# Unread matmuls between TensorE's own, in the prologue, step 0 and the start of step 1 of a fused attention and feed-forward kernel

## The chip, the core and the metric

The kernel runs on one core of one Trainium2 chip. The metric is the device time of one execution in microseconds (us); the number given for a kernel is the median of several runs. Engines are named as in the profile: PE (TensorE matmuls), PEld (its weight loads), DVE (VectorE), ACT (ScalarE), POOL (GpSimd) and SP (SyncE, which issues nearly all transfers).

## What is computed

The input X has 16 batches of 256 rows of 128 values. Per batch:

```
Xn = (X - mean) / sqrt(var + 1e-5)
Q, K, V, G = split(Xn @ W_in.T + b_in)            # 16 heads of 8 values each
sq   = |q|^2 + |k|^2 - 2 q.k                      # for each head, 256 x 256
W    = (1e-4 + sqrt(max(sq, 0))) ** -2, rows divided by (1e-4 + their sum)
A    = W @ V
x    = layernorm(X + X + (G * A) @ W_out.T + b_out)
x    = layernorm(x + int8_quantised(x) @ int8_quantised(rhs) * scales)
```

## The kernel before

The 16 batches go through in pairs, one pair to a step, with eight steps (s = 0 to 7) behind a prologue. Inside a step the parts of one batch are numbered b = 0 and b = 1. Each engine has its own list of work, written out by hand in a function `step(s)` of its block; the order on each engine is that of the text, and semaphores tie the engines together. Nothing is planned at run time.

One batch goes through these stages, the names being those of the code:

- `x_transpose` (PE, L728): the normalised rows are transposed into PSUM tile `pm`. ACT copies them out to `xnT` (`evict_xT`, L324).
- `project_qk` (PE, L740): four float32 matmuls of 128x256 (L745) and two short bias matmuls (L746) make Q and K in `pm`. ACT squares them and copies them to `rest` (`qk_evict`, L588, lines 594 and 595).
- `head_sums` (PE, L749, matmuls at L755): the sums of squares per head. DVE copies them behind Q and K in `rest` (`evict_head_sums`, L1007, the copy at L1012).
- `project_vg` (PE, L759, matmuls at L765 and L766): V and the gates G, copied out by `evict_vg` (L304) on ACT or DVE.
- `split` (POOL, L505, lines 510, 513 and 516; for the very first batch DVE's `split_first_batch`, L1014): Q, K and the sums are split into three bf16 parts.
- `send` and `fetch` (SP, L369 and L383): the parts go to DRAM, and come back laid out as `qop` and `kop`, the operands of the distances (the transfers of `fetch` are issued at L390). The first batch is fetched in two halves.
- `distances` (PE, L769, matmuls at L785): per pair of heads four bf16 matmuls with 78 rows, 128x256 each, into one of two PSUM tiles `sq_ps[0]` and `sq_ps[1]`; pair p + 2 waits until DVE has read pair p.
- `clamp` (DVE, L1022, line 1031) reads them out to `wts`; `ln` (L626) and `sig` (L631) on ACT work on 4096 columns at a time with a table load whenever the function changes; `square(c)` (POOL, L488, line 493) ends it.
- `weigh` (PE, L790, matmuls at L808): the weights times V, one step later, and then the rest of attention and the feed-forward in PSUM tile `fm`, from step 2 on.

While step s computes the distances of its pair, it also projects the pair of step s + 1. In step 1 PE's list begins with `distances(1, 0, 0, 2)`, `x_transpose(2, 0)`, `project_qk(2, 0)`. POOL also normalises later input in step 0 (`normalise_ahead`, L495, line 497).

The prologue of PE starts with four transposes of the input weights and then takes both batches of step 0 through the stages above. Between the two it transposes `W_out` and `rhs` into `fm`, and after `project_qk(0, 1)` the quantised `rhs` and its scales, also into `fm`. DVE, in this order: the biases, the statistics of the first pair, the weights' layout (`w_ok`), statistics of 20 input tiles (L1227, `EARLY`), `evict_head_sums(0, 0)`, `split_first_batch`, the scale and quantisation of `rhs` from `fm` (L1275 to L1284), statistics and variance of the remaining input tiles (L1227, L1233, L1235), `evict_head_sums(0, 1)`, the clearing of `av_ps`, the scales of the later input (`rstd_ok`), and the copies of `rhs` from `fm`, which end with `rhs_ok` (L1294).

Of the kernel before, what the change touches and what calls it, by code (L numbers as in the profile page):

```python
# [35 lines left out]
PART = 128  # L36
# [44 lines left out]
def attention_block(nc, X, W_in, b_in, W_out, b_out, rhs, out):  # L81
# [9 lines left out]
    with ctx:  # L91
# [35 lines left out]
        identb = sb("identb", [PART, PART], BF16)  # L127
# [50 lines left out]
        sq_ps = [pb(f"sq_ps{i}", [PART, PAIR]) for i in range(2)]  # L178
        av_ps = pb("av_ps", [PART, CH, T])
        pm = pb("pm", [PART, 512])  # L180
        fm = pb("fm", [PART, 512])
# [33 lines left out]
        for b, (av, sums, ps) in enumerate(((av_ps[:, :, :], avs[:, :, :], pm), (  # L215
# [16 lines left out]
        wr_tr, wr_ok, rhs_ok, rq_tr, av_zero = (  # L232
            sem("wr_tr"), sem("wr_ok"), sem("rhs_ok"), sem("rq_tr"), sem("av_zero"))
# [39 lines left out]
        def all_steps(step):  # L273

            for s in range(NG):
                step(s)
# [447 lines left out]
        def _(pe):  # L724
            def tr(dst, src, idn):
                return nc.tensor.transpose(dst, src, idn)  # L726

            def x_transpose(t, b):  # L728
                g = t * GB + b
                if t < FILL:  # L730
                    pe.wait_ge(xn_ok, g + 1)
                else:
                    pe.wait_ge(x_in[b], 16 * t)
                if not is_first(g):
                    pe.wait_ge(vg_ev, g)
                for n in range(TT):
                    last = tr(pm[:, n * PART:(n + 1) * PART], xn[b][:, n, :], ident[:, :])
                last.then_inc(xT_mm, 1)

            def project_qk(t, b):  # L740
                g = t * GB + b
                pe.wait_ge(xT_ev, g + 1)
                for side in range(2):
                    a = pm_qk[:, side, :]
                    nc.tensor.matmul(a, w_qk[:, side, :], xnT[:, :], start=True, stop=False)  # L745
                    last = nc.tensor.matmul(a, bias[:, side * D:(side + 1) * D], ones[:, :], start=False, stop=True)  # L746
                last.then_inc(qk_mm, 1)

            def head_sums(t, b):  # L749
                g = t * GB + b  # L750
                pe.wait_ge(values_ok, g + 1)
                if is_first(g):
                    pe.wait_ge(sel_ok, 1)
                for side in range(2):
                    last = nc.tensor.matmul(pm[32 * side:32 * side + H, 0:T], head_sel[:, side, :], squares[:, side, :],  # L755
                                            start=True, stop=True)
                last.then_inc(sums_mm, 1)
# [11 lines left out]
            def distances(t, b, p0, p1):  # L769
                for p in range(p0, p1):  # L770
                    i = t * (GB * PAIRS) + b * PAIRS + p
                    if isinstance(t, int) and t == 0 and b == 0:
                        if p == 0:
                            pe.wait_ge(op_half, 16 * READS)
                        if p == PAIRS // 2:
                            pe.wait_ge(op_in[b], 16 * READS)
                    elif p == 0:
                        pe.wait_ge(op_in[b], 16 * READS * (t + 1))
                    if not (isinstance(i, int) and i < 2):
                        pe.wait_ge(sq_ok, i - 1)  # L780
                    for hh in range(2):
                        h = 2 * p + hh
                        for n in range(TT):
                            c = (hh * TT + n) * T
                            last = nc.tensor.matmul(sq_ps[p % 2][:, c:c + T],  # L785
                                                    kop[b][:, h * T + n * PART:h * T + (n + 1) * PART],
                                                    qop[b][:, h * T:(h + 1) * T], start=True, stop=True)
                    last.then_inc(sq_mm, 1)
# [65 lines left out]
            def step(s):  # L854
                p = s + 1 < NG
                part_1, part_2 = (F_MAIN[s % 2], F_MAIN[1 - s % 2])
                if s == 0:
                    x_transpose(s + 1, 0)
                    distances(s, 0, 0, 3)
                    project_qk(s + 1, 0)  # L860
                    distances(s, 0, 3, 4)
                    head_sums(s + 1, 0)
                    distances(s, 0, 4, 6)
                    project_vg(s + 1, 0)
                    distances(s, 0, 6, 8)
                    distances(s, 1, 0, 1)
                    x_transpose(s + 1, 1)
                    distances(s, 1, 1, 2)
                    project_qk(s + 1, 1)
                    distances(s, 1, 2, 5)  # L870
                    head_sums(s + 1, 1)
                    distances(s, 1, 5, 8)
                    project_vg(s + 1, 1)
                elif s == 1:
                    distances(s, 0, 0, 2)
                    x_transpose(s + 1, 0)
                    project_qk(s + 1, 0)
                    distances(s, 0, 2, 4)
                    head_sums(s + 1, 0)
                    distances(s, 0, 4, 5)  # L880
                    weigh(s - 1, 0, 0, 2, A_MAIN[0])
                    distances(s, 0, 5, 8)
                    project_vg(s + 1, 0)
                    distances(s, 1, 0, 1)
                    weigh(s - 1, 0, 2, 4, A_MAIN[0])
                    x_transpose(s + 1, 1)
                    distances(s, 1, 1, 4)
                    tokens_first(s - 1, 0, A_MAIN[0])
                    distances(s, 1, 4, 6)
                    project_qk(s + 1, 1)  # L890
                    distances(s, 1, 6, 8)
                    head_sums(s + 1, 1)
                    project_vg(s + 1, 1)
                else:
                    distances(s, 0, 0, 2)
                    weigh(s - 2, 1, 0, 2, A_MAIN[1])
                    distances(s, 0, 2, 4)
                    if p:
                        x_transpose(s + 1, 0)
                    weigh(s - 2, 1, 2, 4, A_MAIN[1])  # L900
                    distances(s, 0, 4, 6)
                    if s >= 3:
                        q_transpose(s - 3, part_2)
                    if p:
                        project_qk(s + 1, 0)
                    distances(s, 0, 6, 8)
                    tokens_first(s - 2, 1, A_MAIN[1])
                    if p:
                        head_sums(s + 1, 0)
                    if s >= 3:  # L910
                        feed_forward(s - 3, part_2)
                    distances(s, 1, 0, 2)
                    if p:
                        project_vg(s + 1, 0)
                    o_transpose(s - 2, part_1)
                    distances(s, 1, 2, 3)
                    weigh(s - 1, 0, 0, 2, A_MAIN[0])
                    if p:
                        x_transpose(s + 1, 1)
                    weigh(s - 1, 0, 2, 4, A_MAIN[0])  # L920
                    if p:
                        project_qk(s + 1, 1)
                    distances(s, 1, 3, 5)
                    tokens_first(s - 1, 0, A_MAIN[0])
                    distances(s, 1, 5, 6)
                    if p:
                        head_sums(s + 1, 1)
                    project_out(s - 2, part_1)
                    distances(s, 1, 6, 8)
                    if p:  # L930
                        project_vg(s + 1, 1)
# [3 lines left out]
            for c in range(4):  # L935
                last = tr(pm[:, c * PART:(c + 1) * PART], wload[:, c, :], ident[:, :])
            last.then_inc(w_tr, 1)
            pe.wait_ge(w_ok, 1)
            x_transpose(0, 0)
            pe.wait_ge(bias_in, 16)  # L940
            project_qk(0, 0)
            head_sums(0, 0)
            project_vg(0, 0)

            pe.wait_ge(wo_in, 16)
            tr(fm[:, 0:D], wo_load[:, :], ident[:, :])
            pe.wait_ge(rhs_in, 16)
            tr(fm[:, D:2 * D], rhs_sb[:, :], ident[:, :]).then_inc(wr_tr, 1)
            x_transpose(0, 1)
            project_qk(0, 1)  # L950

            pe.wait_ge(wr_ok, 2)
            tr(fm[:, 2 * D:3 * D], rhs_r[:, :], ident[:, :])
            tr(fm[:, 3 * D:4 * D], rhs_bc[:, :], ident[:, :]).then_inc(rq_tr, 1)
            head_sums(0, 1)
            project_vg(0, 1)
            all_steps(step)
            weigh(NG - 2, 1, 0, 2, A_MAIN[1])
            weigh(NG - 2, 1, 2, 4, A_MAIN[1])
# [447 lines left out]
```

## Time and profile before

| what | us |
|---|---|
| median of 3 runs | 394.61 |
| lowest and highest of them | 390.9 and 395.27 |
| time of the profiled execution | 393.13 |
| its span, first to last instruction | 391.2 |
| busy in the span: PE, DVE, ACT, POOL | 299.2, 302.2, 316.8, 316.3 |

The profile is that of one execution. Starts and durations are in microseconds from the start of the span. In lines of the timeline, "[a <-X]" tells for how long the engine had been idle and what ended that. The duration of a matmul in the profile includes its way through the array; matmuls that follow each other overlap.

### The profile page before, as it was taken

The numbers are of one execution on the slowest core, as the hardware profiler recorded it, in microseconds if no ns is written. First come the engines' busy times: TensorE is split into PE (matmuls) and PEld (weight loads), VectorE is DVE, ScalarE is ACT, GpSimd is POOL, SyncE is SP. The second block draws the span as 40 slices with busy tenths as digits, with TensorE's granted clock in tenths as the row PEclk, the third lists the DMA queues.
The fourth block names the chain that finished last, engine by engine and source line by source line (L and its number), as shares of the span: only waits on it lengthen the run. The fifth ranks groups of instructions, "written<-read, shape, count | busy, mean of one in ns | idle before, by whom it ended". The sixth has DMA issues, their size and how long they took to land.

```text
span 391.2 us, 6014 instructions
## 1 busy us (share of the span) xinstructions
PE 299.2 (76%) x2216; PEld 159.2 (41%) x2216; DVE 302.2 (77%) x691; ACT 316.8 (81%) x234; POOL 316.3 (81%) x165
## 2 busy tenths in 40 slices
PE   1487989985987978988878877869798778639850
PEld 0133444443343544544434534444445344424430
DVE  6585567567586689968995799659958996896986
ACT  1322789999978898799999999998889999996603
POOL 5408999999897999789999999999889986493400
PEclk9999999999597997898999999987979958957965
DMA  7233567738551825065516651585146560000001
GB/s 208 74 113 95 165 204 228 206 84 191 129 138 54 223 89 152 3 189 162 151 39 178 177 147 39 160 186 143 52 137 148 149 163 2 27 28 0 10 19 54
DMA packets 35510, 46.13 MB, mean 118 GB/s; under 512 B 2719, under 2 KB 27555, under 8 KB 33104
## 3 DMA queue, kind: packets, MB, share of 16 engines
q1 hardware_dynamic: 34954, 45.50, 42.1%
q8 instruction: 17, 0.28, 0.3%
q10 hardware_dynamic: 528, 0.26, 0.2%
q14 instruction: 11, 0.09, 0.1%
HBM read 30.54 MB, written 15.20 MB: 117 GB/s over the span
## 4 chain that ended last, share of the span: by engine, by line
DVE 23%; PE 22%; POOL 21%; ACT 12%; DMA 9%; issue 8%; SPq 4%; ACTq 0%; DVEq 0%
POOL wts L493 13%; DVE wts L1031 7%; DMA kop<-parts 7%; PE av_ps L808 6%; ACT wts L634 5%; SPq L390 3%; PE sq_ps L785 3%; POOL rest L513 3%; POOL parts_sb L516 3%; POOL parts_sb L510 3%; PE pm L745 2%; ACT wts L629 2%; DMA sums<-parts_sb 2%; DVE y L1084 2%; PE fm L837 2%
## 5 line engine op out<-in xcount | busy, mean ns | idle before, releaser
L493 POOL TENSOR_TENSOR wts<-wts 128x2048 f32<-128x2048 f32 x59 | 211.7, 3614 | 17.8 <-ACT wts L634 17.8
L1031 DVE TENSOR_SCALAR wts<-sq_ps 128x1024 f32<-128x1024 f32 x128 | 150.9, 1213 | 31.0 <-PE sq_ps L785 30.5
L629 ACT ACTIVATE wts<-wts 128x4096 f32<-128x4096 f32 x32 | 114.8, 3612 | 8.5 <-DVE wts L1031 8.4
L634 ACT ACTIVATE wts<-wts 128x4096 f32<-128x4096 f32 x32 | 114.8, 3617 | 0.1
L785 PE MATMUL sq_ps<-qop,kop 78*128 78x256 bf16 x512 | 86.1, 314 | 25.9 <-DVE wts L1031 14.3
L808 PE MATMUL av_ps<-wts,vg 128*9 128x256 f32 x960 | 70.4, 444 | 4.3 <-DVE wts L1102 2.7
L785 PEld LDWEIGHTS sq_ps<-qop,kop 78*128 78x128 bf16 x512 | 49.3, 109 | 58.5 <-DVE wts L1031 25.1
L808 PEld LDWEIGHTS av_ps<-wts,vg 128*9 128x9 f32 x960 | 26.0, 101 | 39.3 <-issue 21.5
L510 POOL CAST parts_sb<-rest 128x768 bf16<-128x768 f32 x30 | 24.7, 825 | 21.1 <-DVE rest L1012 20.1
L299 DVE COPY avs<-av_ps 128x1024 f32<-128x1024 f32 x14 | 17.1, 1218 | 22.9 <-PE av_ps L808 22.9
L765 PE MATMUL pm<-w_vg,xnT 128*128 128x256 f32 x64 | 27.2, 515 | 3.1 <-DVE rest L1012 3.1
L745 PE MATMUL pm<-xnT,w_qk 128*128 128x256 f32 x64 | 27.9, 526 | 1.5 <-ACT xnT L296 1.5
L513 POOL TENSOR_TENSOR rest<-rest,parts_sb 128x768 f32<-128x768 f32 x15 | 24.7, 1647 | 1.2
L516 POOL TENSOR_TENSOR parts_sb<-rest,parts_sb 128x768 bf16<-128x768 f32 x15 | 24.7, 1645 | 1.2
L726 PE MATMUL av_ps<-ident,avs 128*128 128x128 f32 x120 | 18.6, 306 | 7.8 <-DVE avs L299 7.2
L726 PE MATMUL pm<-ident,xin 128*128 128x128 f32 x32 | 8.0, 341 | 15.8 <-ACT xin L578 7.6
L594 ACT ACTIVATE squares<-pm 128x512 f32<-128x512 f32 x16 | 9.4, 587 | 13.2 <-PE pm L746 13.2
L726 PEld LDWEIGHTS av_ps<-ident,avs 128*128 128x128 f32 x120 | 15.5, 158 | 10.6 <-DVE avs L299 9.6
L497 POOL TENSOR_SCALAR wts<-wts,mv,std 128x128 f32<-128x128 f32 x24 | 18.7, 800 | 0.0
L755 PE MATMUL pm<-squares,head_sel 128*16 128x256 f32 x64 | 12.4, 473 | 7.6 <-ACT rest L595 7.6
L296 ACT ACTIVATE vg_stage<-pm 128x128 f32<-128x128 f32 (+1 forms) x30 | 7.1, 310 | 10.4 <-PE pm L766 10.4
L765 PEld LDWEIGHTS pm<-w_vg,xnT 128*128 128x128 f32 x64 | 11.7, 229 | 9.4 <-DVE rest L1012 6.6
(166 smaller groups left out, 384.4 us busy)
## 6 DMA issues: line engine op xcount, KB each, us to landing
qop<-parts SPq DMA_DIRECT2D x15, 576.0 KB
kop<-parts SPq DMA_DIRECT2D x45, 192.0 KB
parts<-parts_sb SPq DMA_DIRECT2D x32, 192.0 KB, 2.3
vg<-vg_stage SPq DMA_DIRECT2D x16, 272.0 KB, 2.2
vg<-vg SPq DMA_DIRECT2D x8, 544.0 KB, 8.4
xres<-in_L_attn_X SPq DMA_DIRECT2D x8, 256.0 KB, 3.0
out<-z SPq DMA_DIRECT2D x7, 256.0 KB, 2.3
xin<-xn SPq DMA_DIRECT2D x12, 128.0 KB, 7.0
```

The lines of the kernel that those rows point to most:

```text
L493: nc.gpsimd.tensor_tensor(a, a, a, ALU.mult).then_inc(w_pool, 1)
L510: nc.gpsimd.tensor_copy(parts[:, l, :], rest[:, :]).then_inc(split_step, 1)
L513: nc.gpsimd.tensor_tensor(rest[:, :], rest[:, :], parts[:, l, :], ALU.subtract).then_inc(split_step, 1)
L516: nc.gpsimd.tensor_tensor(parts[:, l + 1, :], rest[:, :], parts[:, l, :], ALU.subtract).then_inc(split_ok, 1)
L629: nc.scalar.activation(a, a, ACT.Ln, scale=LN_SCALE).then_inc(ln_ok, 1)
L634: nc.scalar.activation(a, a, ACT.Sigmoid, scale=-0.5, bias=SIG_BIAS).then_inc(sig_ok, 1)
L726: return nc.tensor.transpose(dst, src, idn)
L745: nc.tensor.matmul(a, w_qk[:, side, :], xnT[:, :], start=True, stop=False)
L765: nc.tensor.matmul(a, xnT[:, n * PART:(n + 1) * PART], wv, start=True, stop=False)
L785: last = nc.tensor.matmul(sq_ps[p % 2][:, c:c + T], kop[b][:, h * T + n * PART:h * T + (n + 1) * PART], qop[b][:, h * T:(h + 1) * T], star ...
L808: last = nc.tensor.matmul(w.av[32 * j:32 * j + VW, c, :], vg[u][:, b * TT + kt, h * VW:(h + 1) * VW], wts[u][:, at:at + T], start=(kt == 0 ...
L1031: nc.vector.tensor_scalar(wts[u][:, at:at + PAIR], sq_ps[p % 2][:, :], SQ_FLOOR, None, ALU.max).then_inc(sq_ok, 1)
```

## The change

A new helper of PE, `keep_busy(n, to)`, issues n bf16 matmuls with the 128x128 identity `identb` as the weights and the same identity four times side by side as the moving operand (512 columns), into the first 512 columns of `fm`, or of another PSUM tile. Nothing reads what they write. The calls: in the prologue 48 such matmuls into `sq_ps[1]`, 24 of them between the transposes of the weights and the wait for `w_ok`; in step 0 13 calls with two each, into `fm`; in step 1 three calls with two each, into `fm`. At the start of step 0, after `x_transpose(1, 0)`, PE also waits for `rhs_ok`, since `fm` must have been read. Some calls of `distances` are split in two so that a call of `keep_busy` fits in between; their order is not changed.

```diff
+            def keep_busy(n, to=None):
+
+                moving = identb[:, :].unsqueeze(1).to_broadcast([PART, 4, PART])
+                dst = (fm if to is None else to)[:, 0:4 * PART].rearrange("p (r n) -> p r n", r=4)
+                for _ in range(n):
+                    nc.tensor.matmul(dst, identb[:, :], moving, start=True, stop=True)
+
                 if s == 0:
                     x_transpose(s + 1, 0)
-                    distances(s, 0, 0, 3)
+                    pe.wait_ge(rhs_ok, 1)
+                    distances(s, 0, 0, 1)
+                    keep_busy(2)
+                    distances(s, 0, 1, 3)
                     project_qk(s + 1, 0)
+                    keep_busy(2)
                     distances(s, 0, 3, 4)
+                    keep_busy(2)
                     head_sums(s + 1, 0)
-                    distances(s, 0, 4, 6)
+                    distances(s, 0, 4, 5)
+                    keep_busy(2)
+                    distances(s, 0, 5, 6)
                     project_vg(s + 1, 0)
-                    distances(s, 0, 6, 8)
+                    keep_busy(2)
+                    distances(s, 0, 6, 7)
+                    keep_busy(2)
+                    distances(s, 0, 7, 8)
+                    keep_busy(2)
                     distances(s, 1, 0, 1)
                     x_transpose(s + 1, 1)
+                    keep_busy(2)
                     distances(s, 1, 1, 2)
                     project_qk(s + 1, 1)
-                    distances(s, 1, 2, 5)
+                    keep_busy(2)
+                    distances(s, 1, 2, 3)
+                    keep_busy(2)
+                    distances(s, 1, 3, 5)
                     head_sums(s + 1, 1)
-                    distances(s, 1, 5, 8)
+                    keep_busy(2)
+                    distances(s, 1, 5, 6)
+                    keep_busy(2)
+                    distances(s, 1, 6, 8)
                     project_vg(s + 1, 1)
+                    keep_busy(2)
                 elif s == 1:
-                    distances(s, 0, 0, 2)
+                    distances(s, 0, 0, 1)
+                    keep_busy(2)
+                    distances(s, 0, 1, 2)
                     x_transpose(s + 1, 0)
                     project_qk(s + 1, 0)
+                    keep_busy(2)
                     distances(s, 0, 2, 4)
+                    keep_busy(2)
                     head_sums(s + 1, 0)
...
             last.then_inc(w_tr, 1)
+            keep_busy(24, sq_ps[1])
             pe.wait_ge(w_ok, 1)
             x_transpose(0, 0)
+            keep_busy(2, sq_ps[1])
             pe.wait_ge(bias_in, 16)
             project_qk(0, 0)
+            keep_busy(4, sq_ps[1])
             head_sums(0, 0)
+            keep_busy(2, sq_ps[1])
             project_vg(0, 0)
+            keep_busy(2, sq_ps[1])
...
             x_transpose(0, 1)
+            keep_busy(2, sq_ps[1])
             project_qk(0, 1)
+            keep_busy(4, sq_ps[1])
...
             tr(fm[:, 3 * D:4 * D], rhs_bc[:, :], ident[:, :]).then_inc(rq_tr, 1)
+            keep_busy(4, sq_ps[1])
             head_sums(0, 1)
+            keep_busy(2, sq_ps[1])
             project_vg(0, 1)
+            keep_busy(2, sq_ps[1])
```

## Rows read from the trace of the kernel before

**Rows 1.** Page, part 2: granted clock in 40 slices of the span, tenths of full speed

```profile
PEclk9999999999597997898999999987979958957965
```

**Rows 2.** Groups of PE instructions, forms apart, in 12 to 80 us: busy, mean ns | idle

```profile
L785 PE MATMUL sq_ps<-qop,kop 78*128 78x256 bf16 x84 | 20.5, 417 | 3.4 <-DMA kop<-parts 2.0 <-DVE wts L1031 1.4
L745 PE MATMUL pm<-xnT,w_qk 128*128 128x256 f32 x20 | 11.9, 697 | 1.5 <-ACT xnT L296 1.5
...
L755 PE MATMUL pm<-squares,head_sel 128*16 128x256 f32 x20 | 5.2, 622 | 1.9 <-ACT rest L595 1.9
```

**Rows 3.** The same view in 81 to 94 us

```profile
L745 PE MATMUL pm<-xnT,w_qk 128*128 128x256 f32 x4 | 1.3, 405 | 0.0
```

**Rows 4.** Timeline of PE, the first two runs of `weigh`: start, duration, operation

```profile
76.79 3.60 PE L808 MATMUL av_ps<-wts,vg 128*9 128x256 f32 x32
...
84.94 1.92 PE L808 MATMUL av_ps<-wts,vg 128*9 128x256 f32 x32
```

**Rows 5.** Stretches of 10 us: busy PE, PEld, DVE, ACT, POOL; PEclk; DMA; GB/s

```profile
60.00:70.00 10.00, 9.12 (x34) 4.33 (x32) 8.04 (x11) 9.96 (x6) 9.77 (x9) 1.00 0.80 256
...
90.00:100.00 10.00, 6.28 (x37) 3.44 (x35) 6.62 (x12) 9.97 (x7) 8.85 (x4) 0.88 0.87 181
```

**Rows 6.** Waits in 0 to 130 us: total us, times, longest us

```profile
POOL parts_sb L510 <- DVE rest L1012: 17.4, 3, 15.7
```

**Rows 7.** Timeline, 0 to 35 us: start, duration, operation [idle before, what ended it]

```profile
3.75 1.09 PE L726 MATMUL pm<-ident,wts 128*128 128x128 f32 x4 [3.75 <-DMA wts<-in_L_attn_W_in]
...
12.46 0.66 PE L726 MATMUL pm<-ident,xin 128*128 128x128 f32 x2 [7.62 <-ACT xin L578]
...
13.23 3.96 DVE L1227 BATCH_NORM_STATS2 wts<-wts 128x6 f32<-128x128 f32 x20 [1.88 <-DMA wts<-in_L_attn_X]
13.66 0.50 PEld L745 LDWEIGHTS pm<-xnT,w_qk 128*128 128x128 f32 x2 [0.94 <-DMA bias<-wts]
...
17.85 1.04 PE L755 MATMUL pm<-squares,head_sel 128*16 128x256 f32 x4 [1.18 <-ACT rest L595]
19.01 0.42 DVE L1012 COPY rest<-pm 48x256 f32<-48x256 f32 x1 [1.81 <-PE pm L755]
...
23.15 0.29 DVE L1275 TENSOR_SCALAR w_out<-fm 128x128 f32<-128x128 f32 x1 [0.55 <-PE fm L726]
...
28.65 0.18 DVE L1235 TENSOR_SCALAR mv<-mv 128x28 f32<-128x28 f32 x1
...
28.79 1.04 PE L755 MATMUL pm<-squares,head_sel 128*16 128x256 f32 x4 [0.56 <-ACT rest L595]
...
29.88 0.42 DVE L1012 COPY rest<-pm 48x256 f32<-48x256 f32 x1 [1.05 <-PE pm L755]
...
30.36 0.82 POOL L510 CAST parts_sb<-rest 128x768 bf16<-128x768 f32 x1 [15.70 <-DVE rest L1012]
...
33.07 0.27 DVE L1294 COPY rhs_b<-fm 128x128 f32<-128x128 f32 x1
```

**Rows 8.** Timeline of PE, 35 to 70 us

```profile
35.47 1.92 PE L785 MATMUL sq_ps<-qop,kop 78*128 78x256 bf16 x8
...
43.93 1.89 PE L785 MATMUL sq_ps<-qop,kop 78*128 78x256 bf16 x8 [0.18 <-DMA kop<-parts]
...
52.12 1.03 PE L785 MATMUL sq_ps<-qop,kop 78*128 78x256 bf16 x4 [1.83 <-DMA kop<-parts]
...
68.95 0.64 PE L726 MATMUL pm<-ident,xin 128*128 128x128 f32 x2
```

**Rows 9.** Timeline of ACT, steps 0 to 2

```profile
53.62 0.38 ACT L296 ACTIVATE xnT<-pm 128x256 f32<-128x256 f32 x1 [1.10 <-PE pm L726]
...
69.67 0.37 ACT L296 ACTIVATE xnT<-pm 128x256 f32<-128x256 f32 x1
...
110.70 3.62 ACT L629 ACTIVATE wts<-wts 128x4096 f32<-128x4096 f32 x1 [0.93 <-DVE wts L1031]
...
117.21 3.62 ACT L629 ACTIVATE wts<-wts 128x4096 f32<-128x4096 f32 x1 [1.92 <-DVE wts L1031]
```

## The prediction

> **What bounds the kernel now.** I read the row of the granted clock first, then the groups of PE's instructions in two stretches, then busy time by stretches, then the waits, and last the timeline of each engine up to 100 us.
>
> The row of the granted clock shows full speed in the first ten slices [rows 1]. The durations say otherwise: the reader is to see that a matmul of L745 takes 697 ns in 12 to 80 us [rows 2] and 405 ns in 81 to 94 us [rows 3], and that the 32 matmuls of the first `weigh` take 3.60 us at 76.79 and the same 32 take 1.92 us at 84.94 [rows 4]. So PE runs at 1.2 GHz from the start to about 80 us and at 2.4 GHz from there; a page that shows full clock before its first change is not to be taken at its word. This is what the change can win: everything that PE does in the first 80 us could take about half as long.
>
> What that is worth depends on who waits for PE. In 60 to 70 us ACT is busy 9.96 of 10 us and POOL 9.77, and ACT still 9.97 in 90 to 100 us [rows 5]. POOL's one long wait is 15.7 us, for the sums of the prologue's second batch; its two other waits of that kind in 130 us make 1.7 us [rows 6]. From 30.36 us, where `split(1)` begins [rows 7], POOL works with hardly a break to 98 us. So a faster PE inside steps 0 and 1 finds two full engines, and the time can only come out of the prologue: what counts is how much earlier POOL's `split(1)` starts, and how much earlier ACT gets past 53.62 us, where it waited 1.10 us for a transpose behind the second operand transfer [rows 8, 9]. That transfer hangs on `split(1)` through SP.
>
> **The cost of one added matmul.** The trace has none of 128x512 in bf16. The nearest row is L785 with 256 columns: eight take 1.89 us and four 1.03 us [rows 8], so 0.215 us each, and 0.43 us for 512 columns at the low clock; by the ratio of [rows 4] 0.23 us at the high one. From above it is bounded by the float32 matmul of L745, 0.70 us [rows 2], from below by half of 0.43 us. I take 0.43 and 0.23, since the form is that of L785 twice as wide.
>
> **The 24 at the start.** They begin at 3.75 + 1.09 = 4.84 us [rows 7], where PE was idle for 7.62 us. All at the low clock they end at 4.84 + 24 x 0.43 = 15.2, all at the high one at 10.4. I take the rise to come halfway: 4.84 + 12 x 0.43 + 12 x 0.23 = 12.8 against the 12.46 at which `x_transpose(0, 0)` began. These 0.3 us cost nothing, since `project_qk(0, 0)` could not start before the bias had landed at 13.66 [rows 7]; the transpose at the high clock and ACT's copy end at about 13.6.
>
> Does the clock rise at all? PE was busy 9.12 of 10 us in 60 to 70 us, and its matmuls there still ran at 1.2 GHz [rows 2, 5]; it rose only behind the 3.60 us of `weigh` [rows 4], the one stretch with wide float32 matmuls packed back to back. The Trainium skill says in "TensorE: Matmul & The Clock Gate", section "What's actually happening", that throttled is the default and that activity releases it. On that rule alone the 24 matmuls release it and the sum is the forecast below; on the busy row alone nothing that looks busy need release it and the sum is that of the second rival. I side with release, because the added matmuls come like those of `weigh`, with nothing between them.
>
> **First batch.** At the high clock `project_qk` saves 4 x (11.9/20 - 1.3/4) = 1.1 us on its float32 part [rows 2, 3] and about 0.3 on the bias part, `head_sums` half of 1.04 us. So its sums could be ready 1.9 us earlier than 19.01. DVE allows less: its 20 statistics run from 13.23 to 17.19 ahead of the copy [rows 7]. The copy moves from 19.01 to 17.2: 1.8 us.
>
> **Second batch.** PE needed 19.01 to 29.83 for it. It saves 1.4 (`project_vg`) + 1.4 (`project_qk`) + 0.5 + 0.7 (four transposes), and loses about 1.0 because the two calls of four around the transposes of `rhs` (8 x 0.23 + 0.35 = 2.2 us) are longer than ACT's 1.18 us between `project_qk` and `head_sums`. That is 7.8 us in place of 10.8. DVE again allows less: from its first copy at 19.01 to the end of the variance at 28.83 it has its own list, 9.8 us with one wait of 0.55 us for PE, which goes [rows 7]. So the second copy starts at 17.2 + 9.3 = 26.5 in place of 29.88. With 0.1 us for hand-overs that is **3.3 us**, and what is late next is DVE, not PE. POOL's `split(1)`, the transfers behind it and ACT at 53.62 all follow.
>
> **The new wait.** `rhs_ok` comes with the copy at 33.07 to 33.34, `distances(0, 0, 0, 1)` began at 35.47 [rows 7, 8]. Both move: the copy by 3.3 to 30.1, the distances at most to 31.1, since `x_transpose(1, 0)` ahead of them waits for ACT's rows, which wait for DVE's scales just before that copy. Behind the wait stand all distances; cost 0, and 1 us at the most if the scales were quicker.
>
> **Step 0 and step 1.** 32 added matmuls, 7.4 us at the high clock, 13.8 at the low one. With PE at half its work they lie in waits: for the second half of the first operands (43.93, then about 40.6), for the second operands (52.12, then 48.8), and for DVE's reads. I count 0. If the clock falls in one of these waits they lie on PE's path instead; that is the first rival.
>
> **Sum.** The profiled execution took 393.13 us (span 391.2); less 3.3 gives 389.8. It lies 1.5 us under the median of 394.61, so on the median I predict **391.3 us**. From 98 us on the steps repeat on engines that are full, so the gain should be carried to the end unchanged, give or take the clock's falls later on, which the three runs before (390.9 to 395.27) show to be worth about 2 us.
>
> **Rivals.**
> *The clock falls in step 0 and the added matmuls hold up the distances.* PE is at 1.2 GHz again from the wait before 40.6 us. Distances 4 to 7 and `project_vg` took 43.93 to 50.29; with eight added matmuls, 6.4 + 8 x 0.43 = 9.8, they end at 50.4, past the transfer (48.8). From there to `x_transpose(2, 0)` it was 68.95 - 52.12 = 16.8, of which 0.9 idle; with 14 more it is 16.8 - 0.9 + 6.0 = 21.9, so 72.3 in place of 68.95. ACT had reached its copy at 69.67, 0.1 us behind the end of that transpose [rows 8, 9], so ACT is 3.3 us late: 397.9 us. Each us at full clock between 40.6 and 72.3 gives back about one; slower than before if there are under 3.3 us of them, the full forecast from 6.6 on. For it: PE stands still for some 3 us ahead of 40.6. Against it: long rows of distances and added matmuls without a gap, as at the rise.
> *The clock never rises in the prologue.* The first 24 then delay `project_qk` by 2.9 us, the other 24 are longer than their waits by 0.5 + 0.3 in the first batch and by about 3.8 in the second (0.9 between the batches and behind the transpose, 2.9 around the transposes of `rhs`): 7.5 us, 402.1.
> *It does more.* PE also stays at full clock at 98 to 108 us, where the eleventh slice shows half [rows 1]. ACT's next two waits, 0.93 and 1.92 us, go [rows 9]: 391.3 - 2.9 = 388.4. For it: the added matmuls raise the clock early in step 1. Against it: they end in its first third, and the fall came behind PE's wait near 95 us.
>
> **Chances.** Forecast 0.55, first rival 0.2, second 0.07, third 0.18. A change under 1% (3.9 us) is about what a measurement of this kernel cannot tell from none. The forecast's 3.3 us lies just inside; with the spread of the runs I give a quarter of it to "faster", so faster 0.18 + 0.14 = 0.32. Slower by over 1%: the second rival and a fifth of the first, 0.11. The rest, 0.57, is within 1%. Range: from under the third rival, 387.0, to the end of the first, 398.0.
>
> **What would show it.** Right: L745 in 12 to 30 us near 405 ns; `split(1)` near 27.0; distances 4 near 40.6, the second batch near 48.8; ACT's copy for it near 50; `x_transpose(2, 0)` before 66.4. The 24 matmuls end near 12.8. Wrong: L745 at 697 ns in the prologue, or in 41 to 69 us with PE busy throughout and ACT idle ahead of that copy; or `split(1)` waiting for PE and not for DVE.

## The result and the profile after

| | before | changed |
|---|---|---|
| median, us (20 runs each) | 393.62 (390.78 to 398.93) | 390.67 (388.31 to 394.05) |
| profiled execution, us | 393.13 | 389.71 |
| its span, us | 391.2 | 387.8 |
| busy PE, DVE, ACT, POOL, us | 299.2, 302.2, 316.8, 316.3 | 303.9, 301.7, 316.4, 316.1 |

The ratio is 0.9929, with an interval of 0.9902 to 0.9957: about 2.8 us less (1.7 to 3.9). The forecast was 3.3 us less; between the medians it is 2.95. Ratios, here and below, are to the kernel before on the same chip and leave out runs over 1.5% above the fastest of their kernel (two of six in e1 and in e4), while medians are of all runs; the profile of e2 is of such a run, so its later part is not compared. `keep_busy` moves later lines of PE's block by 7: `project_qk` is at L752, `head_sums` at L762, `distances` at L792, `keep_busy` itself at L733. DVE's lines move by 40, so that its copy of the sums is at L1052. The mean granted clock of the profile fell from 0.891 to 0.860, though PE was at 1.2 GHz for less of the span: the stretch ahead of the first recorded change, 80 us before and 9.4 us now, counts as full speed in it.

PE's groups in 12 to 30 us of the changed kernel (busy us, mean ns of one | idle before):

```profile
L733 PE MATMUL sq_ps<-identb 128*128 128x512 bf16 x26 | 7.3, 381 | 0.0
...
L752 PE MATMUL pm<-xnT,w_qk 128*128 128x256 f32 x8 | 2.8, 427 | 0.2 <-ACT xnT L296 0.2
L762 PE MATMUL pm<-squares,head_sel 128*16 128x256 f32 x8 | 1.2, 384 | 0.2 <-ACT rest L595 0.2
```

The reader is to see 427 ns where 697 stood [rows 2], close to the 405 that stood behind the rise [rows 3]: the prologue now runs at 2.4 GHz. Its timeline (start, duration, operation, idle before):

```profile
4.69 7.70 PE L733 MATMUL sq_ps<-identb 128*128 128x512 bf16 x24
...
8.96 0.15 PEld L733 LDWEIGHTS sq_ps<-identb 128*128 128x128 bf16 x1 [0.28 <-issue]
9.38 2.51 PEld L733 LDWEIGHTS sq_ps<-identb 128*128 128x128 bf16 x12 [0.27 <-issue]
...
13.31 3.96 DVE L1267 BATCH_NORM_STATS2 wts<-wts 128x6 f32<-128x128 f32 x20 [1.53 <-DMA wts<-in_L_attn_X]
13.90 0.30 PEld L752 LDWEIGHTS pm<-xnT,w_qk 128*128 128x128 f32 x2 [0.66 <-DMA bias<-wts]
...
17.56 0.42 DVE L1052 COPY rest<-pm 48x256 f32<-48x256 f32 x1 [0.28 <-PE pm L762]
...
25.36 0.61 PE L762 MATMUL pm<-squares,head_sel 128*16 128x256 f32 x4
...
26.55 0.18 DVE L1275 TENSOR_SCALAR mv<-mv 128x28 f32<-128x28 f32 x1
26.65 0.41 DVE L1052 COPY rest<-pm 48x256 f32<-48x256 f32 x1
...
27.12 0.82 POOL L510 CAST parts_sb<-rest 128x768 bf16<-128x768 f32 x1 [12.03 <-DVE rest L1052]
...
29.83 0.28 DVE L1334 COPY rhs_b<-fm 128x128 f32<-128x128 f32 x1
```

The first weight loads of the 24 are 0.43 us apart, and the last twelve take 2.51 us together, 0.21 us each: the clock rose at about 9.4 us. Against [rows 7], the sums of the second batch are copied at 26.65 in place of 29.88, right behind DVE's variance, and `split(1)` starts at 27.12 in place of 30.36.

Step 0 did not keep that clock. PE's timeline:

```profile
35.34 0.60 PE L792 MATMUL sq_ps<-qop,kop 78*128 78x256 bf16 x4
...
36.30 0.61 PE L762 MATMUL pm<-squares,head_sel 128*16 128x256 f32 x4
41.82 1.04 PE L792 MATMUL sq_ps<-qop,kop 78*128 78x256 bf16 x4 [4.90 <-DMA kop<-parts]
42.65 1.06 PE L733 MATMUL fm<-identb 128*128 128x512 bf16 x2
...
49.67 0.96 PE L792 MATMUL sq_ps<-qop,kop 78*128 78x256 bf16 x4
50.47 0.60 PE L733 MATMUL fm<-identb 128*128 128x512 bf16 x2
50.90 0.60 PE L792 MATMUL sq_ps<-qop,kop 78*128 78x256 bf16 x4
51.34 0.38 PE L726 MATMUL pm<-ident,xin 128*128 128x128 f32 x2
...
65.84 0.39 PE L726 MATMUL pm<-ident,xin 128*128 128x128 f32 x2
```

Four matmuls of the distances take 0.60 us before the wait of 4.90 us and 1.04 behind it; from 50.47 on they and the added ones are fast again. In between PE has no gap, so from 41.82 to 50.9 the added matmuls are on its path. They hardly cost time there: the trace records the last of the second operands' transfers as landed at 50.53 us, and their distances began at 50.90. (Where PE is seen to wait for these operands, its wait ends 0.04 or 0.05 us behind that record: 49.33 and 49.38 in the second profile of this kernel, 52.08 and 52.12 in the kernel before.) The landing moved by 1.55 us, from 52.08 to 50.53, while `split(1)` moved by 3.2. ACT's copies answer to [rows 9]:

```profile
51.76 0.38 ACT L296 ACTIVATE xnT<-pm 128x256 f32<-128x256 f32 x1 [5.82 <-PE pm L726]
...
67.81 0.37 ACT L296 ACTIVATE xnT<-pm 128x256 f32<-128x256 f32 x1
```

ACT had waited 5.82 us, and is 1.86 us earlier than before at both copies: 1.55 from the landing and 0.3 from PE, whose distances and transpose are shorter now and began 0.3 us late.

### The profile page after: what moved, and what is told of

Same layout as the page of the kernel before. It is cut to its first block, busy times and chain, and to the rows that moved or that the text cites. A ratio compares the mean times of both kernels' runs of the same rounds, so it can differ in the third digit from the quotient of the medians.

```text
span 387.8 us, 6175 instructions
## 1 busy us (share of the span) xinstructions
PE 303.9 (78%) x2296; PEld 161.7 (42%) x2296; DVE 301.7 (78%) x691; ACT 316.4 (82%) x234; POOL 316.1 (82%) x165
## 4 chain that ended last, share of the span: by engine, by line
PE 30%; DVE 22%; ACT 21%; issue 9%; DMA 8%; POOL 6%; SPq 3%; ACTq 0%; DVEq 0%
ACT wts L629 8%; PE av_ps L815 7%; DVE wts L1071 6%; DMA kop<-parts 5%; PE sq_ps L792 5%; ACT wts L634 5%; PE pm L772 3%; PE fm L844 2%; POOL wts L493 2%; SPq L390 2%; PE av_ps L726 2%; DMA sums<-parts_sb 2%; ACT L634 2%; PE pm L752 2%; PE fm L845 1%
## 5 line engine op out<-in xcount | busy, mean ns | idle before, releaser
L1071 DVE TENSOR_SCALAR wts<-sq_ps 128x1024 f32<-128x1024 f32 x128 | 150.7, 1214 | 31.4 <-PE sq_ps L792 31.1
L792 PE MATMUL sq_ps<-qop,kop 78*128 78x256 bf16 x512 | 81.0, 297 | 27.0 <-DVE wts L1071 14.7
L792 PEld LDWEIGHTS sq_ps<-qop,kop 78*128 78x128 bf16 x512 | 47.7, 105 | 58.0 <-DVE wts L1071 21.4
L772 PE MATMUL pm<-w_vg,xnT 128*128 128x256 f32 x64 | 26.1, 497 | 1.2 <-DVE rest L1052 1.1
L752 PE MATMUL pm<-xnT,w_qk 128*128 128x256 f32 x64 | 22.8, 440 | 2.2 <-ACT xnT L296 2.2
L726 PE MATMUL av_ps<-ident,avs 128*128 128x128 f32 x120 | 17.8, 296 | 8.3 <-DVE avs L299 7.6
L726 PEld LDWEIGHTS av_ps<-ident,avs 128*128 128x128 f32 x120 | 14.6, 152 | 11.3 <-DVE avs L299 10.4
L296 ACT ACTIVATE xnT<-pm 128x256 f32<-128x256 f32 x16 | 5.9, 372 | 14.3 <-PE pm L726 14.3
L762 PE MATMUL pm<-squares,head_sel 128*16 128x256 f32 x64 | 11.2, 432 | 8.0 <-ACT rest L595 8.0
L733 PE MATMUL sq_ps<-identb 128*128 128x512 bf16 x48 | 14.4, 439 | 0.0
```

The lines of the kernel that those rows point to most:

```text
L772: nc.tensor.matmul(a, xnT[:, n * PART:(n + 1) * PART], wv, start=True, stop=False)
L792: last = nc.tensor.matmul(sq_ps[p % 2][:, c:c + T], kop[b][:, h * T + n * PART:h * T + (n + 1) * PART], qop[b][:, h * T:(h + 1) * T], star ...
L1071: nc.vector.tensor_scalar(wts[u][:, at:at + PAIR], sq_ps[p % 2][:, :], SQ_FLOOR, None, ALU.max).then_inc(sq_ok, 1)
```

## The experiments

One table of landmarks (us, one profiled execution each) serves all of them. "ACT copy" is ACT's copy behind `x_transpose(1, 1)`, "split 1, 5, 9" are the starts of POOL's splits; the ratio is to the kernel before, with its interval.

```
kernel               split 1  ACT copy  split 5  split 9   span   median  ratio
before                 30.36     53.62    99.18   178.40  391.2   393.62
before_again           30.51     54.91   100.04   177.43  390.9   395.03  1.0033 [0.9989, 1.0077]
changed                27.12     51.76    97.32   174.69  387.8   390.67  0.9929 [0.9902, 0.9957]
after_again            26.86     50.24    95.81   173.39  386.4   389.47  0.9882 [0.9830, 0.9935]
e1_prologue_only       27.03     51.77    97.34   175.25  389.1   390.34  0.9866 [0.9823, 0.9910]
e2_steps_only          30.58     54.65    99.78                   395.21  1.0001 [0.9970, 1.0033]
e3_without_24          29.42     53.78    99.34   176.80  390.3   392.81  0.9970 [0.9938, 1.0003]
e4_hold                26.81     50.06    95.62   173.74  386.5   391.38  0.9893 [0.9849, 0.9937]
e5_lean_hold           26.88     51.19    96.33   175.96  389.5   391.55  0.9952 [0.9917, 0.9986]
e6_no_fours            27.05     52.03    97.79   177.14  391.5   392.99  0.9982 [0.9948, 1.0017]
e7_early_copy          25.52     49.29    95.87   174.49  387.2   389.39  0.9889 [0.9840, 0.9938]
e8_early_copy_hold     25.45     53.06    98.20   177.39  391.7   394.28  1.0006 [0.9970, 1.0041]
e9_hold_all_waits      25.76     49.48    94.61   172.28  384.5   388.45  0.9847 [0.9785, 0.9909]
```

**e1_prologue_only.**

```diff
                     distances(s, 0, 0, 1)
-                    keep_busy(2)
                     distances(s, 0, 1, 3)
...
```

and so for all 16 calls in steps 0 and 1.

> Only the 48 matmuls of the prologue; the 13 calls of step 0 and the 3 of step 1 are left out. Theory A (the gain is made in the prologue; the matmuls of step 0 cost, since they run at 1.2 GHz behind the wait for the first operands): split(1) starts at 27.1 us as in the changed kernel, ACT's copy for the second batch, which came at 51.8 there, comes at 50.2, and the time is that of the changed kernel or up to 1.5 us less, 389 to 391. Rival B (the matmuls of step 0 are needed, for they raise the clock again at 50 us): PE stays at 1.2 GHz from 41 to 80 us, the gain at 98 us is under 1 us, and the time is 392 or more.

Measured: `split(1)` at 27.03 as in the changed kernel, and the ratio, 0.9866 (0.990 between the medians), shows no loss without the 32 matmuls of the steps. ACT's copy came at 51.77, not at 50.2: PE at the low clock was done early, but the second operands landed at 50.23.

```profile
41.30 1.89 PE L792 MATMUL sq_ps<-qop,kop 78*128 78x256 bf16 x8 [4.64 <-DMA kop<-parts]
...
50.27 1.04 PE L792 MATMUL sq_ps<-qop,kop 78*128 78x256 bf16 x4 [2.61 <-DMA kop<-parts]
51.10 0.64 PE L726 MATMUL pm<-ident,xin 128*128 128x128 f32 x2
```

What follows: the prologue alone makes the gain. The matmuls of steps 0 and 1 raise the clock there, which without them is 1.2 GHz from 41 us to the first `weigh`, and that buys nothing that this measurement can see. Rival B had the clock right and the loss wrong: the fifth split is 1.84 us ahead of the kernel before.

**e2_steps_only.**

```diff
-            keep_busy(24, sq_ps[1])
             pe.wait_ge(w_ok, 1)
             x_transpose(0, 0)
-            keep_busy(2, sq_ps[1])
...
```

and so for all ten calls of the prologue.

> Only the calls in steps 0 and 1; the prologue as before, with the wait for rhs_ok. Theory A: split(1) starts at 30.4 us as before, the added matmuls find PE at 1.2 GHz and hold up the distances; ACT's copy for the second batch comes at 53.6 or up to 2 us later; 394 to 397, no gain. Rival B: the clock rises in step 0 and at least 1.5 us are gained: 392 or less.

Measured: ratio 1.0001, `split(1)` at 30.58, ACT's copy at 54.65. And yet the clock rose in step 0:

```profile
44.57 1.04 PE L762 MATMUL pm<-squares,head_sel 128*16 128x256 f32 x4
45.54 0.61 PE L792 MATMUL sq_ps<-qop,kop 78*128 78x256 bf16 x4
...
53.78 0.61 PE L792 MATMUL sq_ps<-qop,kop 78*128 78x256 bf16 x4 [2.99 <-DMA kop<-parts]
```

PE was fast from 45.5 us, 35 us earlier than before, finished early and stood for 2.99 us until the operands landed. The time did not move. Of theory A, "find PE at 1.2 GHz" was wrong from 45.5 us on; its result, no gain, was right: the operands landed no earlier (53.74 us, against 52.08 and 53.36 in the two profiles of the kernel before). Ahead of 45.5 us the added matmuls did hold PE up: `head_sums(1, 0)` began at 44.57 in place of 42.71, POOL waited 1.11 us for it, and its second split began at 46.14 in place of 44.80. At the fifth split (99.78, against 99.18 and 100.04) nothing is seen of that any more.

**e3_without_24.**

```diff
-            keep_busy(24, sq_ps[1])
             pe.wait_ge(w_ok, 1)
```

> The changed kernel without the 24 matmuls ahead of the wait for the weights; the 24 others of the prologue stay, and the calls of the steps. Theory A (the first 24 raise the clock, the others only hold it): the clock doesn't rise in the first batch, L752 takes 697 ns there, the other 24 are longer than their waits, split(1) starts at 32 us or later, and the time is 394 to 400. Rival C (any of them raise it): L752 near 405 ns by the second batch, split(1) by 29 us, time within 1 us of the changed kernel's.

Measured: `split(1)` at 29.42, ratio 0.9970. Theory A was wrong on the clock and rival C right: it rose on the other calls, in the middle of the first batch's `project_vg`. C's time was wrong: the ratio lies 0.4% above the changed kernel's, some 1.6 us and not under 1, and its interval reaches no gain at all.

```profile
19.62 1.03 PE L733 MATMUL sq_ps<-identb 128*128 128x512 bf16 x2
20.45 1.06 PE L772 MATMUL pm<-w_vg,xnT 128*128 128x256 f32 x2
21.44 0.28 PE L773 MATMUL pm<-bias,ones 3*128 3x256 bf16 x1
21.65 0.70 PE L772 MATMUL pm<-w_vg,xnT 128*128 128x256 f32 x2
```

The 24 at the start therefore don't decide whether the clock rises but when: at 9.4 or at 21 us. That is worth 29.42 - 27.12 = 2.3 us of the 3.2 at `split(1)`.

**e4_hold.**

```diff
                     head_sums(s + 1, 0)
+                    keep_busy(22)
                     distances(s, 0, 4, 5)
...
                     distances(s, 0, 7, 8)
-                    keep_busy(2)
+                    keep_busy(10)
```

> The changed kernel with 22 more added matmuls in the wait for the second half of the first operands (36.9 to 41.8 us in the changed kernel) and 8 more ahead of the second batch's distances. Theory A (the clock fell in that wait, and the added matmuls then held up PE to 50.4 us): L792 and the added matmuls at the high clock from 41.8 us on, ACT's copy at 49.7 in place of 51.8, POOL then the late one, and 1 to 2 us less than the changed kernel: 388.7 to 389.7. Rival D (what ACT gains there is lost at its next wait): ACT's copy earlier but the copy of the sums ahead of the fifth split within 0.5 us of 96.8 us, and the same time as the changed kernel.

Measured: no fall of the clock before 66 us, ACT's copy at 50.06, the fifth split at 95.62, 1.7 us earlier than in the changed kernel's first profile. That this is the work of the hold is not shown: the changed kernel's second profile, without it, has 50.24 and 95.81, and the second operands landed at 49.15 here, at 49.33 there and at 50.53 in the first profile. The ratio, 0.9893 [0.9849, 0.9937], overlaps the changed kernel's, so the gain of 1 to 2 us in time is neither shown nor excluded, and rival D's "same time" is not out either.

**e5_lean_hold.**

```diff
                     head_sums(s + 1, 0)
+                    keep_busy(22)
                     distances(s, 0, 4, 5)
...
                     distances(s, 0, 7, 8)
-                    keep_busy(2)
+                    keep_busy(10)
                     distances(s, 1, 0, 1)
```

with every other call in steps 0 and 1 left out.

> The prologue's 48 matmuls, and in step 0 only 22 in the wait for the second half of the first operands and 10 ahead of the second batch's distances; the other calls of the steps are left out. Theory A (what counts is the clock in the prologue and at the two waits for operands): as in the kernel with all calls and the hold, ACT's copy for the second batch at 50.1 us and the fifth split at 95.6, time within 1 us of that kernel's. Rival (the calls inside the batches hold the clock): PE falls to 1.2 GHz by 50 us and ACT's copy of step 1's first batch, at 66.1 there, comes at 67.8 or later.

```profile
30.44 0.44 PE L726 MATMUL pm<-ident,xin 128*128 128x128 f32 x2 [1.28 <-ACT xin L584]
...
38.54 6.29 PE L733 MATMUL fm<-identb 128*128 128x512 bf16 x22
44.67 1.04 PE L792 MATMUL sq_ps<-qop,kop 78*128 78x256 bf16 x8
...
50.33 0.60 PE L792 MATMUL sq_ps<-qop,kop 78*128 78x256 bf16 x4
```

Measured: ACT's copy at 51.19, ratio 0.9952. The clock was low from 31.1 to 41.3 us, so the 22 ran partly at 0.43 us, from 38.5 on, and held the next distances until 44.67. The second operands had landed at 48.26; behind the 10 added matmuls their distances began at 50.33, 2.1 us late. Theory A's landmarks were missed by 1.1 and 0.7 us. The rival has a fall of the clock, but ACT's later copy at 67.24 is under its 67.8. Nor do the missing calls alone explain the fall at 31.1: e1 has the same list up to 36 us and the same wait of 1.28 us, and its clock stayed up to 37.2. What made the difference is not shown.

**e6_no_fours, e7_early_copy.**

```diff
             project_qk(0, 1)
-            keep_busy(4, sq_ps[1])
...
             tr(fm[:, 3 * D:4 * D], rhs_bc[:, :], ident[:, :]).then_inc(rq_tr, 1)
-            keep_busy(4, sq_ps[1])
             head_sums(0, 1)
```

e7 has on DVE also

```diff
-            input_variance(GT, NB * TT)
             evict_head_sums(0, 1)
+            input_variance(GT, NB * TT)
```

> The changed kernel without the two calls of four around the transposes of rhs in the prologue. Theory E (DVE's own list is the late one in the second batch of the prologue): head_sums(0, 1) ends 0.8 us earlier, at 25.1 us, and the copy of the sums still starts at 26.6 and split(1) at 27.1; the time is that of the changed kernel. Rival F (PE was the late one): the copy and split(1) move 0.8 us to 26.3.

> The same without the two calls of four, and on DVE the copy of the sums of the second batch now stands ahead of the variance of the later input, not behind it. Theory E: the copy starts at 25.1 us and split(1) at 25.6, 1.5 us earlier than in the changed kernel; POOL, full up to 97 us, is 1.5 us earlier throughout, but the fifth split waits for ACT, which hangs on the second operands: it comes 0 to 1.5 us earlier. Rival F: split(1) no earlier than without the two calls alone.

DVE in e6 and, in the second fence, in e7:

```profile
26.48 0.18 DVE L1273 TENSOR_SCALAR mv<-mv 128x28 f32<-128x28 f32 x1
26.57 0.41 DVE L1050 COPY rest<-pm 48x256 f32<-48x256 f32 x1
```

```profile
22.67 1.64 DVE L1265 BATCH_NORM_STATS2 wts<-wts 128x6 f32<-128x128 f32 x8
25.04 0.42 DVE L1050 COPY rest<-pm 48x256 f32<-48x256 f32 x1 [0.73 <-DVE wts L1265]
```

With less for PE to do, the copy in e6 still stands behind the variance, 26.57, and `split(1)` at 27.05: theory E, and DVE is shown to be the bound there. With the copy ahead of the variance, e7's `split(1)` comes at 25.52, 1.6 us earlier; rival F is out. What E did not expect: e6 as a whole gained less (ratio 0.9982 against the changed kernel's 0.9929, the intervals just overlapping). Its clock fell at 29.2 us, ahead of step 0, came back at 39.4, and fell again at 49.7 in a wait of 4.03 us for the second operands, which landed at 50.48. PE then ran at 1.2 GHz to 59.9; ACT's copy came at 52.03, `head_sums(1, 1)` at 60.32 in place of 58.10 and POOL's third split at 62.65 in place of 59.52. That the 1.6 us of e7 reach the end is not shown: its ratio overlaps the changed kernel's, and its fifth split, 95.87, lies between that kernel's two.

**e8_early_copy_hold, e9_hold_all_waits.** e8 is e5 with e7's prologue. e9 is e7 with

```diff
             project_vg(0, 1)
-            keep_busy(2, sq_ps[1])
+            keep_busy(18, sq_ps[1])
...
                     head_sums(s + 1, 0)
+                    keep_busy(4)
...
                     distances(s, 0, 7, 8)
-                    keep_busy(2)
+                    keep_busy(16)
```

> The early copy on DVE and the two holds in step 0, without the other calls of the steps. Theory A: both gains add: split(1) at 25.6 us, ACT's copy for the second batch at 48.6, the fifth split at 94.2, and 3 us less than the changed kernel: 387 to 388.5. Rival D (what is gained up to 98 us is lost later to the clock's falls): the fifth split near 94.2, but the time within 1 us of the changed kernel's.

> The early copy on DVE with all calls of the changed kernel but the two of four, and with added matmuls in all three long waits of PE: 18 in place of 2 at the end of the prologue, 4 more behind head_sums(1, 0), 16 in place of 2 ahead of the second batch's distances. Theory G (early gains reach the end only if PE keeps its high clock through the prologue's end and the waits for operands): no fall before 66 us, ACT's copy for the second batch at 48.4, the fifth split at 94.2 to 95.0, the time 387 to 388.5. Rival D (the later part takes it back): the fifth split before 95.5, but the time within 1 us of the early copy alone, 389.4, or above.

PE in e8:

```profile
31.62 0.69 PE L726 MATMUL pm<-ident,xin 128*128 128x128 f32 x2 [3.89 <-ACT xin L584]
32.10 1.92 PE L792 MATMUL sq_ps<-qop,kop 78*128 78x256 bf16 x8
...
40.31 6.39 PE L733 MATMUL fm<-identb 128*128 128x512 bf16 x22
46.54 1.04 PE L792 MATMUL sq_ps<-qop,kop 78*128 78x256 bf16 x8
```

The early copy moved DVE's scales, and with them ACT's rows, back: PE stood for 3.89 us at the end of the prologue and went on at 1.2 GHz. The 22 meant to fill a wait began late, took 6.39 us and held the distances until 46.54. The second operands landed at 47.72, their distances began at 52.20 only: ACT's copy at 53.06, all of the early copy lost, ratio 1.0006. This is the prediction's first rival in a pure form; neither theory had it at the place where it came.

PE in e9, where that wait is filled too:

```profile
27.43 4.06 PE L733 MATMUL sq_ps<-identb 128*128 128x512 bf16 x18
31.93 0.44 PE L726 MATMUL pm<-ident,xin 128*128 128x128 f32 x2 [0.44 <-ACT xin L584]
...
40.11 0.61 PE L792 MATMUL sq_ps<-qop,kop 78*128 78x256 bf16 x4 [0.97 <-DMA kop<-parts]
...
48.61 0.61 PE L792 MATMUL sq_ps<-qop,kop 78*128 78x256 bf16 x4 [0.23 <-DMA kop<-parts]
```

No fall before 67 us, the fifth split at 94.61, and the lowest time of all, 388.45 us, ratio 0.9847. It beats the kernel before; against the changed kernel (0.9882 in its runs beside it) the intervals overlap. ACT's copy came at 49.48, 1.1 us later than expected, since the operands landed at 48.6. All else came as theory G has it; but 388.45 is also within 1 us of the 389.4 of rival D, so what the held waits add in time is not settled.

**after_again, before_again.** The two kernels once more, unchanged.

> The changed kernel once more, for a second profile. Theory H (what lies behind the fifth split varies by 1 to 2 us from one execution to the next with the clock's later falls, and that is why the gain at the end is not that at 98 us): split(1) at 27.1 and the fifth split at 97.3 within 0.5 us, the stretch from there to the end differs from the first profile's 290.5 by 0.5 us or more. Rival I (the change itself makes the later part 1.5 us shorter): 290.5 within 0.5 us.

> The kernel before once more, for a second profile. Theory H: split(1) at 30.4 and the fifth split at 99.2 within 0.5 us; the stretch from there to the end differs from 292.0 us by 0.5 us or more. Rival I: 292.0 within 0.5 us.

Measured, from the table: `split(1)` repeats within 0.3 us in both. The fifth split doesn't (95.81 and 97.32; 100.04 and 99.18), so theory H was wrong in that; the stretch from there to the end is 290.6 and 290.5 us in the changed kernel, 290.9 and 292.0 before, so that rival I fits the changed kernel and H the one before. What varies within one kernel lies on both sides of the fifth split. Ahead of it, it is the landing of the second operands above all: 50.53 and 49.33 us in the changed kernel, 52.08 and 53.36 before, with ACT's copy at 51.76 and 50.24, 53.62 and 54.91. In after_again PE waits for them:

```profile
40.76 0.61 PE L792 MATMUL sq_ps<-qop,kop 78*128 78x256 bf16 x4 [4.11 <-DMA kop<-parts]
...
41.65 0.91 PE L792 MATMUL sq_ps<-qop,kop 78*128 78x256 bf16 x4
...
49.38 0.61 PE L792 MATMUL sq_ps<-qop,kop 78*128 78x256 bf16 x4 [0.21 <-DMA kop<-parts]
```

In eleven of the thirteen profiles of the table the fifth split starts 45.1 to 45.6 us behind ACT's copy (e6 45.8, e7 46.6): what reaches it is what reaches that copy, which waits for the landing or, in e5 and e8, for held distances. From the ninth split to the end the four profiles show 212.8, 213.5, 213.1 and 213.0 us. A single profile is thus good to about 1.5 us here; the mean of two has the changed kernel 3.4 us earlier at `split(1)`, 3.3 at ACT's copy, 3.0 at the fifth split and 4.0 at the end, and the landing of the second operands 2.8 earlier.

## Why the prediction was right, and where not

- *The clock rises in the prologue*: right. The 24 ended at 4.69 + 7.70 = 12.4 us, forecast 12.8, and the spacing of 0.43 and 0.21 us agrees with the price of 0.43 and 0.23. The Trainium skill ("TensorE: Matmul & The Clock Gate", section "What's actually happening") says that activity releases the throttle; the trace agrees, with the rise at 9.4 us. That the other calls would not do it alone was an assumption made for e3, and wrong.
- *First batch*: the copy forecast at 17.2 came at 17.56. PE, not DVE, was the late one, by 0.28 us, as ACT's copy and the bias let `project_qk` start at 13.9 only.
- *Second batch*: copy forecast at 26.5, measured 26.65, and DVE the bound, shown by e6 and e7. `split(1)`: 3.3 forecast, 3.2 in this profile.
- *The new wait*: cost 0, right. `rhs_ok` came at 30.1, the first distances began at 30.95 behind `x_transpose(1, 0)`.
- *Step 0 counted as 0*: the size was nearly right, the reason was not. The added matmuls were to lie in waits; the clock fell in the wait of 4.90 us, as the first rival has it, and they held PE to 50.9, where the rival had put 50.4. But the operands landed at 50.53 and not at 48.8, so that cost ACT 0.3 us; in after_again the clock was back at 48.6, PE waited 0.21 us for the landing, and the cost was 0. That it could have been more is shown by e5 and e8, where the distances began 2.1 and 4.5 us behind the landing. The second half of the rival didn't come: the clock was back at 50.4, and `x_transpose(2, 0)` began at 65.84, not at 72.3.
- *The transfers and ACT follow `split(1)` by 3.3 us*: this step missed in the profiled execution. The issue of the second operands moved by 3.2 us, their landing by 1.55 and ACT's copy by 1.86. In after_again, with issues within 0.2 us of these, the landing was at 49.33. What delays it is not shown; on the mean of two profiles it moved by 2.8 us.
- *ACT and POOL are full, so a faster PE in steps 0 and 1 buys nothing*: the result is right, by e1 and e2. The reason is only half of it, as ACT stood for 5.82 us ahead of its copy, and there it was the operands' landing that a faster PE could not move.
- *Third rival*: the clock fell again at 94.8 us in the changed kernel, as it had near 98 before.
- The forecast of 3.3 us stood because the sum was carried by `split(1)`, and the ratio's 1.7 to 3.9 us bears it out. That the profiled execution shows 3.4 at its end is luck: it was 1.86 us ahead at the fifth split, and the rest is within what one profile varies; no cause for it is shown. The forecast of 391.3 us started from 394.61, the median of three runs; over twenty runs it is 393.62.

## What to carry to other kernels

Read an engine's clock from the durations of equal instructions as well as from the row of the granted clock. Work that keeps a clock up pays only where the engine is on the path; here that was 25 us of prologue, and the gain ended where the next engine's own list began, so moving that engine's copy ahead of its other work was worth another 1.6 us at `split(1)`. Filler meant for a wait pays back nothing if the clock has fallen before it: the 22 took 4.92 us with the clock up (e4) and 6.29 and 6.39 with it partly down (e5, e8), where they stood on the path. And where the next stage waits for a transfer, look up when the transfer landed before a late engine is blamed: PE's matmuls without a gap up to 50.9 looked like the cause, and were 0.3 us of it.

## What the hardware showed that was not expected

- PE, busy 19.0 of 20 us in 60 to 80 us with its own matmuls, stayed at 1.2 GHz before the change; 24 dense ones raised it at 9.4 us, and pairs of them among the kernel's own did so too (e2 at 45.5 us, e3 at 21).
- The length of a wait did not tell what the clock did. It was low behind PE's waits of 4.90 us (changed), 3.89 us (e8) and 3.17 us (e7), but still high behind 4.11 us in after_again, where it fell at 41.8 us, 1 us after PE had gone on, and behind 2.99 us in e2 it stayed up. Behind 1.28 us at the end of the prologue it stayed high in the changed kernel and in e1, and fell at 31.1 us in e5. The same page of the Trainium skill, section "Loop structure matters more than you think", names long waits for DMA between matmuls as what makes PE cold; these traces agree in that the clock fell in or shortly behind such waits, though not behind each.
- The second operands landed at 52.08 us in one execution of the kernel before and at 53.36 in another, with `split(1)` only 0.15 us apart. With `split(1)` at 26.8 to 27.1 us they landed anywhere from 48.26 (e5) to 50.53 us (changed).
